# Rotary attention in a six-stage decoder kernel: scores, maxima and exponential one head further ahead, projections one slot earlier

## The chip, the cores and the metric

The kernel runs on one core of one Trainium2 chip. Time is the device time of one execution in microseconds, from a program of six stages that follow one another. The engines are TensorE (PE, matrix products and transposes), VectorE (DVE), ScalarE (ACT), GpSimd (POOL) and SyncE (SP, which issues the transfers here).

## What is computed

The reference is a decoder of two layers on x of shape 8 x 256 x 256 (8 sequences, 256 rows, width 256). The change lies in the fourth stage, the rotary attention with 32 query heads of width 64 on 8 key heads:

```python
q = apply_rope((x @ Wq.T + bq) as [B, 32, S, 64]);  k = apply_rope((x @ Wk.T + bk) as [B, 8, S, 64])
v = (x @ Wv.T + bv) as [B, 8, S, 64]
scores = einsum('bkgsd,bktd->bkgst', qg, k) * SCALE * key_weights
scores = where(causal, scores, -inf)
a = softmax(scores);  o = einsum('bkgst,bktd->bkgsd', a, v)
x = _layernorm(x + (o @ Wo.T + bo))
```

Products run in float16 parts: a value is split into a high and a low part, and three products of parts stand for one.

## The kernel before

The stage is `rotary_stage` (L2110). Every engine runs one loop over m from FIRST to LAST (L2192); I call pass m of an engine its slot m. Head m is the m-th of 256 (8 sequences of 32 heads). The order within a slot is written out by hand, and engines meet only by semaphores, so an engine may be ahead of or behind another.

For head m, what follows one another is: scores (PE, `scores`, L2384, into one of two PSUM banks), maxima (DVE, `maxima`, L2551, mask, negated maximum, copy to one of four buffers), exponential (ACT, `exp`, L2472, two instructions and the row sums), three transposes of the probabilities (PE, `turn_probs`, L2393, into one of two PSUM banks TB), high part (ACT, `probs_hi`, L2480), low part (DVE, `probs_lo`, L2556, which empties the bank), product with the values (PE, `mix`, L2409). Transposes of head m wait for the exponential of head m and for the low part of head m-2.

Four heads make a group. Its outputs are scaled by DVE in slots 2, 6, 10, ... (`outputs`, L2564 and L2569), split by POOL one slot later (`split_outputs`, L2299 and L2301), turned by a transfer issued by SP one slot later (`turn_outputs`, L2234), and multiplied with Wo by PE three and four slots after that, in slots that are 3 and 0 modulo 4 (`output`, L2424).

The projections of the next sequence are cut in 13 tiles (x transposed, then keys and values of both row halves, then eight query tiles), and `slot_of` (L2186) says in which slot PE does each (`project`, L2342, L2344, L2357). They share one PSUM bank, PB, so a tile waits until the tile before has been read. Before, they lie in slots 9 (x), 11 (keys), 13 (values), 16 (keys), 18 (values), 21, 23, 26, 28, 31, 1, 4 and 6 (queries), modulo 32. One slot after PE, DVE rotates a key or query tile (`rotate`, L2537, L2541), and for x and values ACT casts a high part (L2447, L2452) and DVE makes the low part (L2520, L2526); POOL adds the two halves of a rotation (`sum_parts`, L2277) in the same slot, ACT casts it one slot later, and POOL makes the low part (`low_part`, L2290, L2287) two slots later. SP turns it four slots after PE. The normalisation of the last sequence stands beside all that, in slots 9 (residual, L2578), 10 (statistics, L2585 to L2592) and 12 (normalised, L2598) of DVE, and in slot 11 of POOL, which raises the variance to the power -1/2 (L200).

Of the kernel before, what the change touches and what calls it, by code (L numbers as in the profile page):

```python
# [26 lines left out]
B = 8  # L27
# [2082 lines left out]
def rotary_stage(k, x_in, x_out, wq, bq, wk, bk, wv, bv, wo, bo, key_w, cos_in, sin_in):  # L2110

    nc, ps, ident = k.nc, k.ps, k.ident
    NH, NKV, HD = 32, 8, 64
# [69 lines left out]
    first_turn = lambda t: 2 * rank[t] if tiles[t][0] == "k" else rank[t] + ST  # L2183
    turns_done = lambda i, x: 16 * ((NTURN * i + x) // SPLITS + 1)

    slot_of = [NH * t // NT - 23 for t in range(NT)]  # L2186
    tile_in_slot = {n % NH: t for t, n in enumerate(slot_of)}
    TWO_BANKS = 9
    SCB, PB, YB, TB, OB = (0, 1), 2, 3, (4, 5), (6, 7)
# [4 lines left out]
    def tile_at(m, kinds):  # L2194
        t = tile_in_slot.get(m % NH)
        if t is None or tiles[t][0] not in kinds:
            return None
        i = (m - slot_of[t]) // NH
        return (i, t) if 0 <= i < B else None
# [4 lines left out]
    with nc.Block() as block:  # L2204
        @block.sync
        def _(sp):
# [41 lines left out]
            w(bo_s[:], bo.partition_broadcast(P), wo_loaded)  # L2248
            w(wo_in.rearrange("p (q n) -> p q n", q=OT), wo.rearrange("(q p) n -> p q n", p=P), wo_loaded)
            for m in range(FIRST, LAST):  # L2250
                if tile_at(m - 4, "k"):
                    i, t = tile_at(m - 4, "k")
                    turn(i, t, 0)
                    turn(i, t, 1)
                if tile_at(m - 4, "q"):
                    i, t = tile_at(m - 4, "q")
                    turn(i, t, 0)
                if m >= 8 and m % G == 0 and (m - 8) // G < B * GROUPS:
                    turn_outputs((m - 8) // G)
                if sequence_at(m, -3) is not None and m // NH + 2 < B:  # L2260
                    load(m // NH + 2)
                if sequence_at(m, NH + 15) is not None:
                    s.store_x(sp, sequence_at(m, NH + 15))
# [6 lines left out]
        def _(pool):  # L2270
# [51 lines left out]
            for m in range(FIRST, LAST):  # L2322
                if tile_at(m - 1, "qk"):
                    sum_parts(*tile_at(m - 1, "qk"))
                if tile_at(m - 3, "qk"):
                    low_part(*tile_at(m - 3, "qk"))
                if m >= 7 and (m - 7) % G == 0 and (m - 7) // G < B * GROUPS:
                    split_outputs((m - 7) // G)
                if m == -5:
                    pool.wait_ge(wo_loaded, WO_ALL)  # L2330
                    keep_x(0)
                if sequence_at(m, 12) is not None and m // NH + 1 < B:
                    keep_x(m // NH + 1)
                if sequence_at(m, NH + RES_LAG + 1) is not None:
                    s.norm_pool(pool, sequence_at(m, NH + RES_LAG + 1))

        @block.tensor
        def _(pe):
# [92 lines left out]
            for m in range(FIRST, LAST):  # L2431
                if 0 <= m < HEADS:
                    turn_probs(m)
                if 0 <= m + 2 < HEADS:
                    scores(m + 2)
                if 0 <= m - 2 < HEADS:
                    mix(m - 2)
                if m >= OUT_LAG and (m - OUT_LAG) % G < ST and (m - OUT_LAG) // G < B * GROUPS:
                    output((m - OUT_LAG) // G, (m - OUT_LAG) % G)
                if tile_at(m, "xkvq"):  # L2440
                    project(*tile_at(m, "xkvq"))

        @block.scalar
        def _(act):
# [31 lines left out]
            def probs_hi(m):  # L2476
                if m >= 4:
                    act.wait_ge(o_ps, m - 3)
                act.wait_ge(t_ps, m + 1)
                act.activation(pT[m % 4][0][:], ps[:, TB[m % 2], 0:W3], ACT.Copy, scale=PSCALE).then_inc(p_hi, 1)  # L2480
# [14 lines left out]
            act.wait_ge(const_ready, 1)  # L2495
            act.activation(bias_hi[:, 0:2 * KVW], kvb_in, ACT.Copy, scale=second[:]).then_inc(b_hi, 1)
            for m in range(FIRST, LAST):
                if 0 <= m + 1 < HEADS:
                    exp(m + 1)
                if 0 <= m < HEADS:  # L2500
                    probs_hi(m)
                if tile_at(m - 1, "x"):
                    turned_x(tile_at(m - 1, "x")[0])
                if m in (-21, -16, -11, -6):
                    query_weights_hi((m + 21) // 5)
                if m == -20:
                    act.wait_ge(qb_weighed, 1)
                    act.activation(bias_hi[:, 2 * KVW:], qb_in, ACT.Copy, scale=second[:]).then_inc(b_hi, 1)
                if tile_at(m - 1, "v"):
                    values(*tile_at(m - 1, "v"))  # L2510
                if tile_at(m - 2, "qk"):
                    high_part(*tile_at(m - 2, "qk"))
                if m in (1, 3, 5, 7):
                    output_weights_hi(m // 2)

        @block.vector
        def _(dve):
# [128 lines left out]
            for m in range(FIRST, LAST):  # L2646
                if 0 <= m - 1 < HEADS:
                    probs_lo(m - 1)
                if tile_at(m - 1, "qk"):
                    rotate(*tile_at(m - 1, "qk"))  # L2650
                if 0 <= m + 2 < HEADS:
                    maxima(m + 2)
                if m >= 6 and (m - 6) % G == 0 and (m - 6) // G < B * GROUPS:
                    outputs((m - 6) // G)
                if tile_at(m - 1, "x") and m >= 0:
                    turned_x(tile_at(m - 1, "x")[0])
                if tile_at(m - 1, "v"):
                    values(*tile_at(m - 1, "v"))
                if m in (-17, -12, -7, -3):
                    a = (-17, -12, -7, -3).index(m)  # L2660
                    query_weights_lo(a)
                    if a + 1 < QUARTERS:
                        query_weights(a + 1)
                    if a == 0:
                        bias_parts(2 * KVW, 2 * KVW + OW, qb_in, 2)
# [424 lines left out]
```

## Time and profile before

| what | us |
|---|---|
| time, median of 3 runs (3271.48 to 3277.26) | 3273.78 |
| the profiled execution's own time | 3280.93 |
| its span, first to last instruction | 3279.2 |
| PE busy in the span | 2883.2 |
| DVE busy | 2264.7 |
| POOL busy | 1867.9 |
| ACT busy | 1812.3 |

The mean granted TensorE clock of the span is 0.960. The rotary stage takes about 620 us of it: the scores of head 0 start at 2374.95, the transposes of head 0 at 2379.78, and the heads end at about 2930. Busy shares over the whole span mix six stages with different limits, so the rows further down are read from this stage alone. In the timeline a line has the start, the duration, the engine, the line of the kernel and what it writes and reads; an idle time before it and what ended it stand in brackets.

### The profile page before, as it was taken

How to read it: one execution, taken by the hardware profiler on the slowest of the kernel's cores; microseconds unless marked ns; L12 is line 12 of the kernel's file. 1: busy time of each engine (PE TensorE's matmuls, PEld its weight loads, DVE VectorE, ACT ScalarE, POOL GpSimd, SP SyncE). 2: the span in 40 equal slices, each digit the busy share in tenths (PEclk: the TensorE clock that was granted, in tenths of full speed). 3: DMA queues.
4: the chain of work that ended last, by engine and by line, in shares of the span. 5: the costliest groups of instructions: out<-in, count | busy, mean ns of one | idle time of the engine just before them, and what ended most of it. 6: DMA issues, size and time to landing. Idle time of an engine off the chain costs nothing. (4 is left out here: it accounts for less than half of the span.)

```text
span 3279.2 us, 65100 instructions
## 1 busy us (share of the span) xinstructions
PE 2883.2 (88%) x21844; PEld 2019.7 (62%) x21844; DVE 2264.7 (69%) x6594; ACT 1812.3 (55%) x4159; POOL 1867.9 (57%) x1779
## 2 busy tenths in 40 slices
PE   7779989989989989989989989959589899978979
PEld 6636756756756756756756756736266666655666
DVE  4567767767767767767767767736688888875656
ACT  5446546546546546546546545534277677755544
POOL 0057667667667667667657756710356556547720
PEclk8899999999999999999999999979899999999979
DMA  1136626526526527627526526520344544435510
GB/s 42 34 106 123 108 47 129 107 48 129 104 48 130 104 45 133 104 46 134 100 46 134 101 45 116 96 56 30 104 74 82 85 85 82 82 80 197 169 63 27
DMA packets 794454, 293.14 MB, mean 89 GB/s; under 512 B 721024, under 2 KB 768648, under 8 KB 793868
## 3 DMA queue, kind: packets, MB, share of 16 engines
q1 hardware_dynamic: 794126, 288.98, 43.3%
q8 instruction: 179, 2.93, 0.4%
q14 instruction: 149, 1.22, 0.1%
HBM read 100.13 MB, written 12.58 MB: 34 GB/s over the span
## 5 line engine op out<-in xcount | busy, mean ns | idle before, releaser
L984 PE MATMUL ps<-cross_pT_sb,cross_v_sb 128*128 128x256 f16 (+1 forms) x4992 | 711.6, 273 | 52.7 <-DVE cross_pT_sb L1240 52.6
L1108 ACT ACTIVATE cross_sc_sb<-cross_sc_sb,cross_nmx_sb 128x1024 f32<-128x1024 f32 (+1 forms) x512 | 493.5, 964 | 204.3 <-DVE cross_nmx_sb L1265 202.0
L984 PEld LDWEIGHTS ps<-cross_pT_sb,cross_v_sb 128*128 128x128 f16 (+1 forms) x4992 | 471.6, 98 | 182.3 <-DVE cross_pT_sb L1240 66.5
L830 POOL TENSOR_TENSOR cross_stage_sb<-cross_sc_sb,cross_stage_sb 128x1024 f16<-128x1024 f32 x256 | 546.0, 2133 | 20.6
L828 POOL CAST cross_stage_sb<-cross_sc_sb 128x1024 f16<-128x1024 f32 x256 | 265.6, 1038 | 416.8 <-ACT cross_sc_sb L1108 415.6
L1260 DVE CUSTOM_DVE_ANT_0 cross_sc_sb<-ps,cross_mask_sb,cross_nm_sb 128x512 f32<-128x512 f32 (+1 forms) x768 | 452.1, 589 | 64.9 <-PE ps L948 63.8
L1240 DVE TENSOR_TENSOR cross_pT_sb<-ps,cross_pT_sb 128x512 f16<-128x512 f32 (+1 forms) x512 | 249.2, 487 | 160.7 <-ACT cross_pT_sb L1091 160.7
L948 PE MATMUL ps<-cross_kT_lo_sb,cross_qT_hi_sb 128*128 128x512 f16 (+1 forms) x1024 | 341.9, 334 | 0.0
L948 PE MATMUL ps<-cross_kT_hi_sb,cross_qT_hi_sb 128*128 128x512 f16 (+1 forms) x1024 | 340.3, 334 | 1.2 <-DVE cross_nm_sb L1260 1.2
L948 PE MATMUL ps<-cross_kT_hi_sb,cross_qT_lo_sb 128*128 128x512 f16 (+1 forms) x1024 | 340.8, 333 | 0.0
L1091 ACT CAST cross_pT_sb<-ps 128x512 f16<-128x512 f32 (+1 forms) x512 | 212.9, 416 | 165.4 <-PE ps L957 165.3
L2472 ACT ACTIVATE rotary_sc_sb<-rotary_sc_sb,rotary_nm_sb 128x128 f32<-128x128 f32 (+1 forms) x512 | 228.0, 447 | 98.7 <-DVE rotary_nm_sb L2551 98.6
L957 PE MATMUL ps<-ident,cross_sc_sb 128*128 128x128 f32 (+1 forms) x1280 | 223.8, 273 | 10.7 <-DVE cross_v_sb L1232 10.1
L2277 POOL TENSOR_TENSOR rotary_rot_sb<-rotary_byc_sb,rotary_bys_sb 128x512 f32<-128x512 f32 x80 | 102.9, 1286 | 205.0 <-DVE rotary_bys_sb L2541 205.0
L1260 DVE CUSTOM_DVE_ANT_0 cross_sc_sb<-ps,cross_mask_sb 128x512 f32<-128x512 f32 x256 | 176.9, 691 | 48.3 <-PE ps L948 42.4
L957 PEld LDWEIGHTS ps<-ident,cross_sc_sb 128*128 128x128 f32 (+1 forms) x1280 | 159.7, 140 | 78.7 <-issue 20.4
L809 POOL TENSOR_TENSOR cross_rr_sb<-cross_rr_sb,neg_half 128x4 f32<-128x4 f32 x168 | 174.1, 1036 | 14.0
L2393 PE MATMUL ps<-ident,rotary_sc_sb 128*128 128x128 f32 x768 | 137.3, 288 | 37.7 <-ACT rotary_sc_sb L2472 19.5
L2551 DVE CUSTOM_DVE_ANT_0 rotary_sc_sb<-ps,rotary_cm_sb 128x128 f32<-128x128 f32 (+1 forms) x512 | 161.1, 352 | 6.8 <-PE ps L2384 6.0
L948 PEld LDWEIGHTS ps<-cross_kT_hi_sb,cross_qT_lo_sb 128*128 128x128 f16 x1024 | 100.7, 98 | 91.3 <-issue 0.7
L2556 DVE SCALAR_TENSOR_TENSOR rotary_pT_lo_sb<-ps,rotary_pT_hi_sb 128x384 f16<-128x384 f32 x256 | 141.4, 552 | 19.2 <-ACT rotary_pT_hi_sb L2480 18.7
L2480 ACT ACTIVATE rotary_pT_hi_sb<-ps 128x384 f16<-128x384 f32 x256 | 121.7, 475 | 53.0 <-PE ps L2393 51.7
(417 smaller groups left out, 7359.8 us busy)
## 6 DMA issues: line engine op xcount, KB each, us to landing
cross_bq_sb<-x_bq SPq DMA_DIRECT2D x64, 256.0 KB, 3.6
memory_c_in_sb<-ctxT SPq DMA_DIRECT2D x8, 1601.0 KB, 6.8
cross_mask_sb<-mask SPq DMA_DIRECT2D x48, 256.0 KB, 3.0
memory_v_in_sb<-ctx SPq DMA_DIRECT2D x8, 1536.0 KB
cross_c_in_sb<-ctxT SPq DMA_DIRECT2D x21, 512.0 KB, 5.4
cross_pT_sb<-cross_stage_sb SPq DMA_TRANSPOSE x512, 3.2
rows<-gla_xo_sb SPq DMA_DIRECT2D x8, 256.0 KB, 2.1
cross_v_sb<-x_wq SPq DMA_DIRECT2D x4, 512.0 KB, 8.7
```

The source lines that it names most:

```text
L809: pool.tensor_tensor(rr[0:m, x % 4, :], rr[0:m, x % 4, :], k.neg_half[0:m, 0:NKV], ALU.pow)\
L828: pool.tensor_copy(hi, p).then_inc(split_hi, 1)
L830: pool.tensor_tensor(lo, p, hi, ALU.subtract).then_inc(split_lo, 1)
L948: last = pe.matmul(out[:, 0:w], qT[u % 2][q][:, (n % G) * P:(n % G + 1) * P], kT[kk][:, g, e0:e0 + w], start=q + kk == 0, stop=q == 1)
L957: last = pe.transpose(t_bank(x)[0:rows[e], (e % G) * P:(e % G + 1) * P], sc[n % 3][:, e * P:e * P + rows[e]], ident[:])
L984: last = pe.matmul(ps[:, OB[m % 2], 0:2 * P], v[vv][0:rows[e], e, g * HD:(g + 1) * HD], pT(m % 2, pp, e)[0:rows[e]].rearrange("p g s -> p ...
L1091: act.copy(pT_p[m % 2][0][0:r, G * j - DT:G * j - DT + ne, n % 2, :], t_bank(x)[0:r, 0:ne * P].rearrange("p (e s) -> p e s", e=ne)).then_i ...
L1108: act.activation(piece, piece, ACT.Exp, bias=nmx[:, n % 3:n % 3 + 1], scale=-1.0, accum_out=sums[:, n, part:part + 1]).then_inc(exp_done i ...
L1240: dve.tensor_tensor(lo, t_bank(x)[0:r, 0:ne * P].rearrange("p (e s) -> p e s", e=ne), hi, ALU.subtract)\
L1260: dve.tensor_tensor_reduce(sc[n % 3][:, e0:e0 + w], s_bank(x)[:, 0:w], mask[:, e0:e0 + w], -1.0, 3.0e38 if c == 0 else nm[:, n % 3, c - 1: ...
L2472: last = act.activation(part, part, ACT.Exp, bias=nm[:, m % 4, st:st + 1], scale=-1.0, accum_out=sums[:, n, st:st + 1])
L2551: dve.tensor_tensor_reduce(sc[m % 4][:, a:b], ps[:, SCB[m % 2], a:b], cm[:, a:b], -SCALE, 3.0e38, ALU.add, ALU.min, nm[:, m % 4, st:st + 1 ...
```

## The change

Five things move; no operation is added or removed.

- PE computes the scores of head m+3 in slot m (before m+2), DVE the maxima of m+3 (before m+2), ACT the exponential of m+2 (before m+1).
- ACT does the high part of head m in front of the exponential of its slot, not behind it.
- All 13 tiles lie one slot earlier against the heads, in slots 8 (x), 10, 12, 15, 17, 20, 22, 25, 27, 30, 0, 3 and 5 modulo 32, and with them the one-time preparation of weights. Group outputs, residual, statistics, normalisation and POOL's power keep their slots.
- SP issues the turning of a group's outputs in front of that of a tile of the same slot.
- Since FIRST is `slot_of[0]`, the loops have one more pass.

```diff
-    slot_of = [NH * t // NT - 23 for t in range(NT)]
+    slot_of = [NH * t // NT - 24 for t in range(NT)]
...
             for m in range(FIRST, LAST):
+                if m >= 8 and m % G == 0 and (m - 8) // G < B * GROUPS:
+                    turn_outputs((m - 8) // G)
                 if tile_at(m - 4, "k"):
...
-                if m >= 8 and m % G == 0 and (m - 8) // G < B * GROUPS:
-                    turn_outputs((m - 8) // G)
...
-                if 0 <= m + 2 < HEADS:
-                    scores(m + 2)
+                if 0 <= m + 3 < HEADS:
+                    scores(m + 3)
...
-                if 0 <= m + 1 < HEADS:
-                    exp(m + 1)
                 if 0 <= m < HEADS:
                     probs_hi(m)
+                if 0 <= m + 2 < HEADS:
+                    exp(m + 2)
...
-                if 0 <= m + 2 < HEADS:
-                    maxima(m + 2)
+                if 0 <= m + 3 < HEADS:
+                    maxima(m + 3)
```

The numbers -5, (-21, -16, -11, -6), -20 and (-17, -12, -7, -3), at which the first x is kept and the query weights are prepared, each become one less.

**POOL, slots 11 and 12 of a sequence.** L2299 and L2301 are the split of a group's outputs, L200 the power for the normalisation, L2277 the sum of a rotated key tile, L2308 the kept x, L2287 the keys' low part. Before:

```order
L2299 CAST rotary_o_split_sb<-rotary_o_sb 128x512
L2301 TENSOR_TENSOR rotary_o_split_sb<-rotary_o_sb,rotary_o_split_sb 128x512
L200 TENSOR_TENSOR rotary_rstd_sb<-rotary_ve_sb,neg_half 128x2
L2277 TENSOR_TENSOR rotary_rot_sb<-rotary_byc_sb,rotary_bys_sb 128x512
L2308 TENSOR_TENSOR rotary_xr_sb<-rotary_xb_sb,rotary_bo_sb 128x512
```

and now:

```order
L2277 TENSOR_TENSOR rotary_rot_sb<-rotary_byc_sb,rotary_bys_sb 128x512
L2299 CAST rotary_o_split_sb<-rotary_o_sb 128x512
L2301 TENSOR_TENSOR rotary_o_split_sb<-rotary_o_sb,rotary_o_split_sb 128x512
L200 TENSOR_TENSOR rotary_rstd_sb<-rotary_ve_sb,neg_half 128x2
L2308 TENSOR_TENSOR rotary_xr_sb<-rotary_xb_sb,rotary_bo_sb 128x512
```

The sum of the keys' rotation has moved from behind the power to the front of the split.

**ACT, the x tile.** L2480 is the high part of a head's probabilities, L2472 the exponential in its two pieces, L2447 the cast of the transposed x. Before:

```order
L2472 ACTIVATE rotary_sc_sb,rotary_sums_sb<-rotary_sc_sb,rotary_nm_sb 128x128
L2472 ACTIVATE rotary_sc_sb,rotary_sums_sb<-rotary_sc_sb,rotary_nm_sb 128x256
L2480 ACTIVATE rotary_pT_hi_sb<-ps 128x384
L2447 CAST rotary_xT_sb<-ps 128x512
L2472 ACTIVATE rotary_sc_sb,rotary_sums_sb<-rotary_sc_sb,rotary_nm_sb 128x128
```

and now:

```order
L2480 ACTIVATE rotary_pT_hi_sb<-ps 128x384
L2472 ACTIVATE rotary_sc_sb,rotary_sums_sb<-rotary_sc_sb,rotary_nm_sb 128x128
L2472 ACTIVATE rotary_sc_sb,rotary_sums_sb<-rotary_sc_sb,rotary_nm_sb 128x256
L2447 CAST rotary_xT_sb<-ps 128x512
L2480 ACTIVATE rotary_pT_hi_sb<-ps 128x384
```

High parts and exponentials alternate as before; the tile's cast now stands behind an exponential and in front of a high part.

**DVE, the second values tile of a sequence.** L2564 and L2569 are a group's outputs, L2526 the low half of the values, L2556 the low part of a head's probabilities, L2551 the maxima. Before:

```order
L2564 RECIPROCAL rotary_rs_sb<-rotary_sums_sb 128x8
L2569 SCALAR_TENSOR_TENSOR rotary_o_sb<-ps,rotary_rs_sb 128x512
L2556 SCALAR_TENSOR_TENSOR rotary_pT_lo_sb<-ps,rotary_pT_hi_sb 128x384
L2551 ISA rotary_sc_sb,rotary_nm_sb<-ps,rotary_cm_sb 128x128
L2551 ISA rotary_nm_sb 128x1
L2551 ISA rotary_sc_sb,rotary_nm_sb<-ps,rotary_cm_sb 128x256
L2551 ISA rotary_nm_sb 128x1
L2526 SCALAR_TENSOR_TENSOR rotary_v_sb<-ps,rotary_v_sb 128x512
L2556 SCALAR_TENSOR_TENSOR rotary_pT_lo_sb<-ps,rotary_pT_hi_sb 128x384
```

and now:

```order
L2564 RECIPROCAL rotary_rs_sb<-rotary_sums_sb 128x8
L2569 SCALAR_TENSOR_TENSOR rotary_o_sb<-ps,rotary_rs_sb 128x512
L2526 SCALAR_TENSOR_TENSOR rotary_v_sb<-ps,rotary_v_sb 128x512
L2556 SCALAR_TENSOR_TENSOR rotary_pT_lo_sb<-ps,rotary_pT_hi_sb 128x384
L2551 ISA rotary_sc_sb,rotary_nm_sb<-ps,rotary_cm_sb 128x128
```

The values' half has moved into the slot of the group's outputs.

## Rows read from the trace of the kernel before

**Rows 1.** Busy time by stretch: stretch, length, PE, PEld, DVE, ACT, POOL, clock, DMA

```profile
2519.87:2589.20 69.33, 63.88 (x696) 46.33 (x697) 60.22 (x218) 50.25 (x174) 41.89 (x39) 1.00 0.48 86
2589.20:2662.71 73.51, 65.52 (x697) 46.69 (x697) 60.22 (x218) 50.26 (x174) 41.90 (x39) 0.98 0.50 80
...
sum 422.92, PE 386.64 PEld 278.98 DVE 361.30 ACT 301.54 POOL 251.41; mean PE 64.44 PEld 46.50 DVE 60.22 ACT 50.26 POOL 41.90
```

**Rows 2.** Groups by line, 2395 to 2930: busy, mean ns, idle before

```profile
L2393 PE MATMUL ps<-ident,rotary_sc_sb 128*128 128x128 f32 x748 | 132.7, 286 | 35.0 <-ACT rotary_sc_sb L2472 19.2 <-DVE rotary_pT_lo_sb L2556 14.9
```

**Rows 3.** Timeline, slots 27 to 31: start, duration, engine, line

```profile
2511.87 0.55 PE L2393 MATMUL ps<-ident,rotary_sc_sb 128*128 128x128 f32 x3
...
2513.50 0.49 PE L2393 MATMUL ps<-ident,rotary_sc_sb 128*128 128x128 f32 x3
...
2516.78 0.55 PE L2393 MATMUL ps<-ident,rotary_sc_sb 128*128 128x128 f32 x3
2516.89 0.69 DVE L2537 TENSOR_TENSOR rotary_byc_sb<-ps,rotary_cos_sb 128x512 f32<-128x512 f32 x1 [1.02 <-PE ps L2344]
...
2517.76 0.53 PE L2393 MATMUL ps<-ident,rotary_sc_sb 128*128 128x128 f32 x3
...
2518.16 0.28 DVE L2551 CUSTOM_DVE_ANT_0 rotary_sc_sb<-ps,rotary_cm_sb 128x128 f32<-128x128 f32 x1
...
2518.71 0.55 DVE L2556 SCALAR_TENSOR_TENSOR rotary_pT_lo_sb<-ps,rotary_pT_hi_sb 128x384 f16<-128x384 f32 x1
2518.83 0.40 ACT L2472 ACTIVATE rotary_sc_sb<-rotary_sc_sb,rotary_nm_sb 128x128 f32<-128x128 f32 x1 [0.91 <-DVE rotary_nm_sb L2551]
...
2519.87 0.55 PE L2393 MATMUL ps<-ident,rotary_sc_sb 128*128 128x128 f32 x3 [0.99 <-ACT rotary_sc_sb L2472]
```

**Rows 4.** Timeline, a slot with a group's outputs on DVE

```profile
2528.84 0.28 DVE L2551 CUSTOM_DVE_ANT_0 rotary_sc_sb<-ps,rotary_cm_sb 128x128 f32<-128x128 f32 x1
...
2530.23 0.55 DVE L2556 SCALAR_TENSOR_TENSOR rotary_pT_lo_sb<-ps,rotary_pT_hi_sb 128x384 f16<-128x384 f32 x1
...
2530.92 0.52 PE L2393 MATMUL ps<-ident,rotary_sc_sb 128*128 128x128 f32 x3 [0.71 <-DVE rotary_pT_lo_sb L2556]
```

**Rows 5.** Timeline, slot 10: the x tile's cast and half, then statistics

```profile
2543.22 0.55 PE L2393 MATMUL ps<-ident,rotary_sc_sb 128*128 128x128 f32 x3 [0.16 <-ACT rotary_sc_sb L2472]
...
2544.69 0.58 ACT L2447 CAST rotary_xT_sb<-ps 128x512 f16<-128x512 f32 x1
...
2545.54 0.68 DVE L2520 TENSOR_TENSOR rotary_xT_sb<-ps,rotary_xT_sb 128x512 f16<-128x512 f32 x1
...
2547.47 0.55 DVE L2556 SCALAR_TENSOR_TENSOR rotary_pT_lo_sb<-ps,rotary_pT_hi_sb 128x384 f16<-128x384 f32 x1
```

**Rows 6.** Timeline, slot 19: the second values tile

```profile
2495.37 0.55 PE L2393 MATMUL ps<-ident,rotary_sc_sb 128*128 128x128 f32 x3
...
2497.24 0.58 ACT L2452 ACTIVATE rotary_v_sb<-ps 128x512 f16<-128x512 f32 x1
...
2497.85 0.69 DVE L2526 SCALAR_TENSOR_TENSOR rotary_v_sb<-ps,rotary_v_sb 128x512 f16<-128x512 f32 x1 [0.93 <-ACT rotary_v_sb L2452]
```

**Rows 7.** Timeline, POOL's slots 7 to 11 and what waits for them

```profile
2539.91 1.28 POOL L2277 TENSOR_TENSOR rotary_rot_sb<-rotary_byc_sb,rotary_bys_sb 128x512 f32<-128x512 f32 x1 [2.86 <-DVE rotary_bys_sb L2541]
...
2542.24 0.62 POOL L2299 CAST rotary_o_split_sb<-rotary_o_sb 128x512 f16<-128x512 f32 x1
...
2542.94 1.16 POOL L2301 TENSOR_TENSOR rotary_o_split_sb<-rotary_o_sb,rotary_o_split_sb 128x512 f16<-128x512 f32 x1
...
2546.91 0.28 PE L2424 MATMUL ps<-rotary_wo_hi_sb,rotary_oT_sb 128*128 128x256 f16 x1 [1.29 <-DMA rotary_oT_sb<-rotary_o_split_sb]
...
2547.64 0.71 POOL L200 TENSOR_TENSOR rotary_rstd_sb<-rotary_ve_sb,neg_half 128x2 f32<-128x2 f32 x1
...
2551.21 2.32 DVE L2598 TENSOR_SCALAR rotary_xo_sb<-rotary_z_sb,rotary_mv_sb,rotary_rstd_sb 128x256 f32<-128x256 f32 x2
```

**Rows 8.** Busy time by stretch, after a wait of 3.83 us on PE

```profile
2620.00:2621.00 1.00, 1.00 (x4) 0.45 (x3) 0.00 (x0) 0.00 (x0) 0.00 (x0) 0.50 0.00 0
```

More of the change, by code:

```diff
@@ L2328, in _ @@
                     split_outputs((m - 7) // G)
-                if m == -5:
+                if m == -6:
                     pool.wait_ge(wo_loaded, WO_ALL)
@@ L2497, in _ @@
             for m in range(FIRST, LAST):
-                if 0 <= m + 1 < HEADS:
-                    exp(m + 1)
                 if 0 <= m < HEADS:
                     probs_hi(m)
+                if 0 <= m + 2 < HEADS:
+                    exp(m + 2)
                 if tile_at(m - 1, "x"):
                     turned_x(tile_at(m - 1, "x")[0])
-                if m in (-21, -16, -11, -6):
-                    query_weights_hi((m + 21) // 5)
-                if m == -20:
+                if m in (-22, -17, -12, -7):
+                    query_weights_hi((m + 22) // 5)
+                if m == -21:
                     act.wait_ge(qb_weighed, 1)
@@ L2658, in _ @@
                     values(*tile_at(m - 1, "v"))
-                if m in (-17, -12, -7, -3):
-                    a = (-17, -12, -7, -3).index(m)
+                if m in (-18, -13, -8, -4):
+                    a = (-18, -13, -8, -4).index(m)
                     query_weights_lo(a)
```

## The prediction

> **What bounds the kernel now.** I read the views in this order: the busy time by stretch, to find the stage's period and what fills it; the groups by line, for what TensorE (PE) waits for; then the timeline of a few microseconds at each kind of wait. The stage runs at a steady period of 69.3 us for 32 heads [rows 1]. In one, PE is busy 63.9 us, VectorE (DVE) 60.2, ScalarE (ACT) 50.3. So PE sets the pace, DVE is only 3.7 us behind it, and nearly all that a reordering could win is PE's idle 5.4 us a period. Of the idle time in front of the probability transposes (35.0 us in 535), ACT's exponential ends 19.2 and DVE's low part 14.9 [rows 2]. The rest of PE's idle time is mainly one wait a period for the turned outputs, 1.29 us in most [rows 7].
>
> I call slot m what each engine does in pass m, by its place modulo 32. PE's slot is 0.98 us plain, 1.63 with half an output product and about 3.3 with a projection besides (a projection adds 1.65) [rows 3]. A slot that takes longer is late. Summed over one period of before, the slots are late by 6.8 us: slots 3 (0.85), 8 to 10 (0.8), 11 (1.5), 13 to 15 (1.6), 20, 25 (0.5 each), 30 (1.1). That leaves 62.5 us of work.
>
> **What releases a head's transposes, before.** Let a projection end at time P, which is when the next slot starts. DVE starts rotating at P+0.11 and its maxima 1.27 later, at P+1.38; the low part follows 0.55 after, and the exponential 0.67 after the maxima [rows 3]. The third transposes after P need both. The exponential frees them 1.04 after its start: P+3.09 [rows 3]. The low part, which empties their PSUM bank, frees them 0.69 after its start [rows 4]: P+2.62. Where DVE also has a group's outputs in that slot, the low part comes 1.39 instead of 0.55 after the maxima [rows 4], and frees them at P+3.46. PE itself needs 1.96 us for two plain slots and 2.61 if one has an output half.
>
> **Part 1: scores, maxima and exponential one head further ahead.** The exponential's need moves one head later, so P+3.09 no longer counts; the low part's P+2.62 (P+3.46) stays, as it hangs on transposes, not on scores. On ACT the order of exponentials and high parts is the same as before, since "one ahead, in front" and "two ahead, behind" give one sequence; only other work moves against it. Saved are the lates of slots 25, 30 and 8 to 10: 0.5+1.1+0.8 = 2.4 us a period.
>
> **Part 2: tiles one slot earlier against the heads.** The outputs (DVE in slots 2, 6, ..., PE in slots 0 and 3 modulo 4, GpSimd (POOL) in 3 modulo 4) and the residual, statistics and normalisation (DVE slots 9, 10, 12, POOL's power 11) stay. Tiles move to PE slots 8 (x), 10 and 15 (keys), 12 and 17 (values), 20, 22, 25, 27, 30, 0, 3, 5 (queries). This makes new meetings:
> After slot 0 two plain slots follow (before: one had an output), so transposes 3 are late 2.62-1.96 = 0.7. After slot 5 DVE has outputs: transposes 8 are late 3.46-2.61 = 0.85. Together about the 0.85 of slot 3 before and 0.7 more.
> Values of slot 17: PE's product ends at P, ACT's cast comes at P+1.87 behind an exponential and a high part, DVE's low half at P+2.48 [rows 6]; 0.61 later the probabilities' low part, 0.69 later PE: P+3.78. Before, two output slots stood in between (3.26, late 0.5); now one is plain (2.61): late 1.2, so +0.7.
> x tile: before, ACT's cast came 1.47 after P, DVE's half at P+2.32, and PE may project the keys 0.82 later [rows 5]; an output slot and the wait for turned outputs hid it. Now the cast stands behind the exponential, as the values' does: P+2.48, release P+3.30, and PE gets there after two plain slots: late 1.35.
> Turned outputs: the late group before had the rotated sum and a query's low part in front of its split on POOL, 2.33 us from the sum to the split, 0.70 and then 3.97 to PE's product [rows 7], 7.0 in all. That meeting moves from slot 7 to 23; there the rotation starts about 0.6 us into the slot, behind a low part that outputs held up, and ends 1.27 later, so the product is ready 8.9 us after slot 23 begins and PE wants it at 1.63+1.63+2.63+0.98+0.98 = 7.85 us: late 1.0 in slot 27 instead of 1.5 in slot 11. Issuing the outputs' transposes ahead of a query's on SyncE meets only slots 24 and 4; queries have over four slots to their scores, so it costs nothing, and if that cover were gone it costs one issue, 1.3 us.
>
> **Part 3: the power behind the rotated sum.** This is the dear one. The keys' rotation now runs in DVE slot 11, and POOL's slot 11 reads: sum, split of the outputs, power. Before, the power had no sum in front of it; it ran at 2547.64 and the normalisation at 2551.21 found it done [rows 7]. Now: from the start of DVE's rotation 1.43 to the sum, 1.23 for it, 0.70+1.16 for the split, 0.71 for the power and 0.1 to hand over: 5.3 us until DVE may normalise [rows 7]. DVE itself gets there after 1.27 (rotation), 0.55, 0.46 and 0.55 (maxima, low part, maxima) = 2.8 us. So DVE stands 2.5 us, and behind it stand the low part of head 12, all later maxima, and so PE's transposes 14.
> Is DVE on PE's path there? From its x half to the low part before the rotation it has 1.93 us with statistics [rows 5], residual 0.6, low part 0.47 and maxima with outputs 1.39: 4.4 us. Then transposes 12 are late 1.0. Counted from slot 9: x half at 2.5, low part 10 at 6.9, rotation at 7.4, normalisation at 12.7, low part 12 at 15.0, transposes 14 at 15.7, where PE is ready at 11.9: late 3.8. Behind it the first values' half makes 15 late by 0.65.
>
> **The sum.** Late in a period: 0.7+0.85 (3, 8), 1.35+1.0+3.8+0.65 (10 to 15), 1.2 (20), 1.0 (27) = 10.6 against 6.8: +3.8 us. With sequence normalisation and new keys together there are six periods: +23. PE idle for 3.8 us has a second price. In the 73.51 us period it waited 3.83 us and the clock then stood at 0.50 (1.2 GHz) for over 2 us [rows 8]; PE's busy time rose from 63.88 to 65.52 [rows 1], 1.6 us. Part of it falls into slots that wait for DVE anyway; I take 1.0, bounds 0 and 1.6: +6 (0 to 10). The first period has no statistics: its new lates (x, values) and its saved exponential waits about cancel, -3 to +3. The start gets one more scores product, +0.3; the last period, without tiles, gains about 0.2 in four heads, -1.5. Sum +28 (+15 to +40). The profiled execution took 3280.93 us, span 3279.2; 3309 by it. The median of the runs shown is 3273.78, and since the change is a difference I put it there: **3302 us**.
>
> The Trainium skill, in "TensorE: Matmul & The Clock Gate", Part 1, says that the half clock is the resting state and that activity lifts it, so an idle PE falls back. By that each of the six waits pays in full, 1.6 us, and the sum would be 3306; by the row alone, and with what waiting hides, 3302.
>
> **Rivals.**
> *The lookahead wins.* DVE's stall falls into slack, the power finds its turn, and only the saved exponential waits count: 2.4 us in seven periods and 2 at the end, 3255 us. For it: 19.2 us of PE's idle time end with the exponential [rows 2]. Against: DVE is busy 60.2 of 69.3 and has no slack in slots 9 to 13. The Trainium skill, "Perfetto Trace Analysis", Optimization Strategy, tells one to find the gaps of the busiest engine and make what ends them start sooner; that is this change, and taken alone it gives this rival. 12%.
> *The power is not late enough.* Everything else as above but part 3's 2.5 us: late 8.1, +1.3 a period, no slow clock: +8, 3281 us. It decides if the sum starts over 2 us earlier than I have it. 10%.
> *No difference*: the exponential's waits turn into the low part's and the rest cancels, 3274 us. 6%.
> *The waits meet disturbed DMAs.* Two periods of before had 2.8 and 3.8 us in place of 1.29. If more do, with the clock behind them, +45 and more: 3320 us. 7%.
> My forecast: 65%.
>
> **The numbers.** About 0.2% (6.5 us) can be told from no change. Faster holds the first rival, 12%; same 8% (no difference and the cheap end of the second); slower 80%. The range 3274 to 3319 leaves out the first rival, half of the third and part of the last.
>
> **What would show it.** In the profile after: the period between like heads 73 to 75 us; normalisation (L2598) waiting some 2.5 us for the power (L200) six times; the transposes' idle time by ACT nearly gone and that by DVE's low part up from 14.9 to about 45; the first key product waiting for x's half (L2520) about 1.3 us a period; the granted clock falling about slot 14. Wrong if the normalisation finds its power ready, or if DVE's idle time in slots 9 to 13 stays nought.

## The result and the profile after

The changed kernel takes 3308.83 us (median of 4 runs, 3306.46 to 3311.53) against 3274.20 for the kernel before on the same chip (4 runs, 3271.48 to 3277.26). The ratio is 1.0106, 95% interval 1.0088 to 1.0123: slower by 34.6 us. The forecast was 3302, range 3274 to 3319, with slower at 0.80. The profiled execution took 3306.46 us, span 3304.7.

The busy time by stretch for the six periods that answer to [rows 1] (from the transposes of a head to those of the like head one sequence later: length, then busy PE, PEld, DVE, ACT, POOL, granted clock, share of the DMA engines, GB/s):

```profile
2446.49:2522.83 76.34, 66.05 (x702) 48.25 (x699) 60.32 (x218) 50.07 (x174) 41.74 (x38) 0.96 0.43 77
2522.83:2601.16 78.33, 66.95 (x703) 48.67 (x699) 60.38 (x218) 50.08 (x174) 41.71 (x38) 0.93 0.42 75
...
2679.80:2754.97 75.17, 65.39 (x702) 48.14 (x699) 60.37 (x218) 50.06 (x174) 41.70 (x38) 0.95 0.40 78
...
sum 462.14, PE 397.88 PEld 290.49 DVE 362.14 ACT 300.43 POOL 250.30; mean PE 66.31 PEld 48.41 DVE 60.36 ACT 50.07 POOL 41.72
```

DVE, ACT and POOL do the same work as in [rows 1]. The six periods are 462.14 - 422.92 = 39.2 us longer, 6.5 each. Of that PE's busy time holds (397.88 - 386.64) / 6 = 1.9, the same matmuls at a lower clock, and the rest is PE standing still. The kernel before has two of its six periods lengthened by late turned outputs (73.51 us [rows 1] and 72.07), the changed kernel three (78.2 to 78.6), so the others compare better: 75.2 to 76.3 against 69.3, 6.3 us each.

The waits of the stage, 2385 to 2960 (who waited for what: us in total, times, longest), and the transposes' row of the groups by line, which answers to [rows 2]:

```profile
PE ps L2393 <- DVE rotary_pT_lo_sb L2556: 46.2, 30, 4.6
...
DVE rotary_xo_sb L2598 <- POOL rotary_rstd_sb L200: 13.6, 6, 2.3
PE ps L2393 <- ACT rotary_sc_sb L2472: 9.9, 9, 1.7
PE ps L2342 <- DVE rotary_xT_sb L2520: 8.1, 7, 1.2
```

```profile
L2393 PE MATMUL ps<-ident,rotary_sc_sb 128*128 128x128 f32 x744 | 135.6, 293 | 56.6 <-DVE rotary_pT_lo_sb L2556 46.2 <-ACT rotary_sc_sb L2472 9.9
```

The normalisation waits six times for the power, the key product seven times for x's half, and of the transposes' idle time the exponential's share has gone from 19.2 to 9.9 while the low part's has gone from 14.9 to 46.2. The place of it in the timeline, slots 11 to 14 (start, duration, engine, line), which answers to [rows 7]:

```profile
2546.08 1.27 POOL L2277 TENSOR_TENSOR rotary_rot_sb<-rotary_byc_sb,rotary_bys_sb 128x512 f32<-128x512 f32 x1 [7.19 <-DVE rotary_bys_sb L2541]
...
2547.99 1.16 POOL L2301 TENSOR_TENSOR rotary_o_split_sb<-rotary_o_sb,rotary_o_split_sb 128x512 f16<-128x512 f32 x1
...
2549.10 0.71 POOL L200 TENSOR_TENSOR rotary_rstd_sb<-rotary_ve_sb,neg_half 128x2 f32<-128x2 f32 x1
...
2549.79 1.25 POOL L2308 TENSOR_TENSOR rotary_xr_sb<-rotary_xb_sb,rotary_bo_sb 128x512 f32<-128x512 f32 x1
2549.85 3.48 DVE L2598 TENSOR_SCALAR rotary_xo_sb<-rotary_z_sb,rotary_mv_sb,rotary_rstd_sb 128x256 f32<-128x256 f32 x2 [2.27 <-POOL rotary_rstd_sb L200]
...
2551.01 2.16 POOL L2287 TENSOR_TENSOR rotary_split_sb<-rotary_rot_sb,rotary_split_sb 128x1024 f16<-128x1024 f32 x1
2553.25 0.55 DVE L2556 SCALAR_TENSOR_TENSOR rotary_pT_lo_sb<-ps,rotary_pT_hi_sb 128x384 f16<-128x384 f32 x1
2553.94 0.87 PE L2393 MATMUL ps<-ident,rotary_sc_sb 128*128 128x128 f32 x3 [4.60 <-DVE rotary_pT_lo_sb L2556]
```

Sum, split, power, as forecast; DVE stands 2.27 us. But the normalisation behind it then takes 3.48 us, where it took 2.32 [rows 7]. The forecast had no term for that. Its two instructions have a second kind of wait inside their own duration: they end at 2553.33, 0.16 after POOL's low part of the keys ends at 2553.17.

### The profile page after: what moved, and what is told of

Read it like the earlier page. It is cut to its first block and busy times, and to the rows that moved or that the text cites. A ratio compares the mean times of both kernels' runs of the same rounds, so it can differ in the third digit from the quotient of the medians.

```text
span 3304.7 us, 65100 instructions
## 1 busy us (share of the span) xinstructions
PE 2884.1 (87%) x21844; PEld 2027.3 (61%) x21844; DVE 2262.2 (68%) x6594; ACT 1809.6 (55%) x4159; POOL 1865.6 (56%) x1779
## 5 line engine op out<-in xcount | busy, mean ns | idle before, releaser
L2277 POOL TENSOR_TENSOR rotary_rot_sb<-rotary_byc_sb,rotary_bys_sb 128x512 f32<-128x512 f32 x80 | 102.7, 1283 | 225.0 <-DVE rotary_bys_sb L2541 224.7
L2472 ACT ACTIVATE rotary_sc_sb<-rotary_sc_sb,rotary_nm_sb 128x128 f32<-128x128 f32 (+1 forms) x512 | 226.1, 446 | 3.9 <-DVE rotary_nm_sb L2551 3.9
L2480 ACT ACTIVATE rotary_pT_hi_sb<-ps 128x384 f16<-128x384 f32 x256 | 124.6, 487 | 187.5 <-PE ps L2393 187.0
L2551 DVE CUSTOM_DVE_ANT_0 rotary_sc_sb<-ps,rotary_cm_sb 128x128 f32<-128x128 f32 (+1 forms) x512 | 160.9, 351 | 26.0 <-PE ps L2384 24.4
L1232 DVE SCALAR_TENSOR_TENSOR cross_v_sb<-ps,cross_v_sb 128x512 f16<-128x512 f32 (+1 forms) x104 | 71.8, 690 | 112.3 <-ACT cross_v_sb L1079 112.3
```

Of the source, the lines that this page charges most:

```text
L2472: last = act.activation(part, part, ACT.Exp, bias=nm[:, m % 4, st:st + 1], scale=-1.0, accum_out=sums[:, n, st:st + 1])
L2551: dve.tensor_tensor_reduce(sc[m % 4][:, a:b], ps[:, SCB[m % 2], a:b], cm[:, a:b], -SCALE, 3.0e38, ALU.add, ALU.min, nm[:, m % 4, st:st + 1 ...
```

## The experiments

Twelve kernels, each timed beside the kernel before; the interval behind a time is that of its ratio to the kernel before. Periods are from one x tile (or key tile) to the next, in the middle of the stage. The length of slot 13 is PE's time from the transposes of head 13 to those of head 14, modulo 32, and so on.

### The power first

```diff
             for m in range(FIRST, LAST):
+                if sequence_at(m, NH + RES_LAG + 1) is not None:
+                    s.norm_pool(pool, sequence_at(m, NH + RES_LAG + 1))
                 if tile_at(m - 1, "qk"):
                     sum_parts(*tile_at(m - 1, "qk"))
...
-                if sequence_at(m, NH + RES_LAG + 1) is not None:
-                    s.norm_pool(pool, sequence_at(m, NH + RES_LAG + 1))
```

> The changed kernel with POOL's power (L200) put at the front of its slot 11, ahead of the rotated key sum and the outputs' split; nothing else moves. Theory (part 3): the 2.3 us that the normalisation waits for the power, six times, are gone, DVE reaches the maxima and low part of slots 12 and 13 that much sooner, PE's transposes 14 wait 2.3 instead of 4.6 us, and where the clock no longer falls behind them another 1 to 1.6 us a period is saved: 6 x 2.3 to 6 x 3.9, 3285 to 3295 us. Rival (DVE was late in slots 9 to 13 by its own work and the wait only filled what would be idle): 3305 to 3309, with the normalisation's wait gone all the same.

Measured: 3274.18 us, ratio to before 1.0003 (0.9993 to 1.0014). Putting one instruction of 0.7 us first makes up for the whole loss of the change, which is more than was expected of it (3285 to 3295). Its timeline at the same place:

```profile
2541.02 0.71 POOL L200 TENSOR_TENSOR rotary_rstd_sb<-rotary_ve_sb,neg_half 128x2 f32<-128x2 f32 x1 [5.48 <-DVE rotary_ve_sb L2592]
...
2544.14 1.80 DVE L2598 TENSOR_SCALAR rotary_xo_sb<-rotary_z_sb,rotary_mv_sb,rotary_rstd_sb 128x256 f32<-128x256 f32 x2
2544.64 1.16 POOL L2301 TENSOR_TENSOR rotary_o_split_sb<-rotary_o_sb,rotary_o_split_sb 128x512 f16<-128x512 f32 x1
...
2546.56 0.52 PE L2393 MATMUL ps<-ident,rotary_sc_sb 128*128 128x128 f32 x3 [0.57 <-DVE rotary_pT_lo_sb L2556]
```

The normalisation shrank from 3.48 to 1.80 as well, and again ended 0.14 after an instruction of POOL (2544.64 + 1.16 = 2545.80). Slot 13 fell from 5.73 to 1.71 us: 2.3 for the wait and 1.7 for the shorter normalisation. Slot 15 fell from between 4.65 and 5.27 to 3.31, while slot 14 rose from 1.80 to 2.11, since transposes 15 now wait 1.0 us for the exponential, which a late PE found ready; the clock's share is the net of the two, 1.2 us in the mean. Over six periods that makes 31 us in the two traces; slot 27, where PE waits for turned outputs, was 5.6 shorter besides.

### The casts first

ACT's `turned_x` and `values` between `probs_hi` and `exp`, in the changed kernel:

```diff
                     probs_hi(m)
+                if tile_at(m - 1, "x"):
+                    turned_x(tile_at(m - 1, "x")[0])
+                if tile_at(m - 1, "v"):
+                    values(*tile_at(m - 1, "v"))
                 if 0 <= m + 2 < HEADS:
                     exp(m + 2)
...
-                if tile_at(m - 1, "x"):
-                    turned_x(tile_at(m - 1, "x")[0])
...
-                if tile_at(m - 1, "v"):
-                    values(*tile_at(m - 1, "v"))
```

> The changed kernel with ACT's casts of the x tile and of the values put between the probabilities' high part and the exponential, instead of behind the exponential. Theory (part 2): the first key product's wait for x's half (1.34 us a period, seven periods) and the values' share of the wait of transposes 20 (about 1) go, since the exponential has a whole head to spare: -10 to -17, 3292 to 3299 us. Rival: DVE, not ACT's cast, sets these waits, or what is saved in slot 10 is waited again in slot 14: 3306 to 3311.

Measured: 3298.95 us (ratio 1.0058 to 1.0089), about 10 less than the changed kernel. The key product's wait falls to 1.8 us over six times (0.3 each), and slot 10 from 4.00 to 3.13 us: for the x tile the step stands. The values' share, expected at about 1, did not come: slot 19 only fell from 2.85 to 2.63, and transposes 20 then waited 0.86 us for DVE's low part.

### The lookahead alone, and the rest without it

> The kernel before with the lookahead alone: scores and maxima three heads ahead instead of two, the exponential two ahead and behind the probabilities' high part; tiles, power and SyncE's order as before. Theory (part 1): only the exponential's waits of slots 25, 30 and 8 to 10 go, 2.4 us in seven periods and 1 to 2 us in the last: 3254 to 3262 us. Rival: DVE's maxima further ahead only turn exponential waits into waits for the low part: 3272 to 3276.

> The changed kernel with the lookahead of before (scores and maxima two ahead, exponential one ahead and in front of the high part); the tiles stay one slot earlier, the power behind the rotated sum, SyncE's order as changed. Theory: parts 2 and 3 alone cost what they did plus what the lookahead saved, +35 + 15 to 20: 3322 to 3330 us, with exponential waits back in front of the transposes. Rival: the lookahead brought part of the loss (DVE's further head in slots 9 to 13), so that without it the time is 3300 to 3309.

Measured: the lookahead alone 3268.33 us (0.9967 to 0.9988), a gain of 7 where 12 to 20 were expected; the rest without it 3311.96 us (1.0089 to 1.0125), where 3322 to 3330 were expected, not told apart from the changed kernel. So both theories missed.

In the lookahead alone the undisturbed period went from 69.33 to 68.54. Slots 25, 30 and 8 to 10 are 1.6 us shorter in it and not 2.4: slot 30 gave 0.5 of its 1.1, because transposes 31 still wait for DVE's low part, as the forecast's own rule for two plain slots (P+2.62) has it. The steady wait for turned outputs, 1.29 us in [rows 7], shows where part of that went: the projections and transposes reach the output product sooner, and the outputs are not turned sooner. With the lookahead alone the wait is 0.7 longer, once a period:

```profile
2538.53 0.28 PE L2424 MATMUL ps<-rotary_wo_hi_sb,rotary_oT_sb 128*128 128x256 f16 x1 [1.99 <-DMA rotary_oT_sb<-rotary_o_split_sb]
```

The other kernel does not take away the lookahead alone. With the exponential in front of the high part again, ACT's cast of the x tile stands right behind the high part, and the key product waits 0.3 us instead of 1.2 (slot 10 3.13 us instead of 4.00), as with the casts first, though the tiles lie one slot earlier:

```profile
2549.24 0.39 PE L2342 MATMUL ps<-rotary_wk_hi_sb,rotary_xT_sb 128*128 128x512 f16 x1 [0.30 <-DVE rotary_xT_sb L2520]
```

Slots 2, 24 and 29 are 1.4 us a period longer without the lookahead, but slots 10 and 19 are 1.1 shorter, and slot 27, with its wait for turned outputs, 0.4. So in the changed kernel the exponential's new place on ACT takes back most of what the lookahead gives, and most of the "late 1.35" of the x tile, which the forecast booked to the tiles' new places, belongs to it.

### The power late in the kernel before

```diff
-                if sequence_at(m, NH + RES_LAG + 1) is not None:
-                    s.norm_pool(pool, sequence_at(m, NH + RES_LAG + 1))
+                if sequence_at(m, NH + RES_LAG + 2) is not None:
+                    s.norm_pool(pool, sequence_at(m, NH + RES_LAG + 2))
```

> The kernel before with POOL's power one slot later (12), behind the rotated key sum and the next tile's sum of x and bias; nothing else moves. It makes by hand what part 3 says the change makes by the way. Theory: the normalisation waits some 2 to 2.6 us for the power, six times, and its two halves then run beside POOL's low part of the keys (2.1 us) and get through only where that ends, so PE's transposes 14 wait 3 to 4 us more and run at half clock behind it: +3 to +6 us a period, 3292 to 3310 us. Rival (the loss of the changed kernel comes from the tiles' new places, DVE of before has slack there): within 3 us of before.

Measured: 3296.10 us, ratio 1.0062 (1.0040 to 1.0083), +21.3.

```profile
2548.74 2.53 DVE L2598 TENSOR_SCALAR rotary_xo_sb<-rotary_z_sb,rotary_mv_sb,rotary_rstd_sb 128x256 f32<-128x256 f32 x2 [2.73 <-POOL rotary_rstd_sb L200]
...
2551.88 0.87 PE L2393 MATMUL ps<-ident,rotary_sc_sb 128*128 128x128 f32 x3 [3.55 <-DVE rotary_pT_lo_sb L2556]
```

The wait alone, without any tile moved, makes the chain in the kernel before too: DVE stands, PE stands, and the transposes after it last 0.87 instead of 0.55 (half clock).

### POOL's other work beside the normalisation

```diff
-                if sequence_at(m, 12) is not None and m // NH + 1 < B:
+                if sequence_at(m, 16) is not None and m // NH + 1 < B:
                     keep_x(m // NH + 1)
```

> The changed kernel with POOL's sum of x and bias (L2308, 1.25 us) four slots later (16 instead of 12). The normalisation's two halves (L2598) took 3.48 us together in the changed kernel against 2.31 in the one before and 1.80 with the power first; each seems to end only where an instruction of POOL ends. Theory: the power still comes late (wait of 2.3 us stays), but one POOL instruction less stands beside the halves: 2.3 to 2.6 us instead of 3.48, 0.9 to 1.2 us saved six times, 3300 to 3304 us. Rival (the halves are slow for another reason, their own operands or DVE's queue): 3.4 us as before and 3307 to 3310.

Measured: 3300.03 us (1.0058 to 1.0092), 8.8 less than the changed kernel for one POOL instruction that runs as long as before, in another slot. The normalisation is 0.95 shorter, 5.7 us over six; the rest of the 8.8 is not accounted for, and the kernel's own times lie between 3295.9 and 3307.4.

```profile
2551.80 2.12 POOL L2287 TENSOR_TENSOR rotary_split_sb<-rotary_rot_sb,rotary_split_sb 128x1024 f16<-128x1024 f32 x1
2551.86 2.53 DVE L2598 TENSOR_SCALAR rotary_xo_sb<-rotary_z_sb,rotary_mv_sb,rotary_rstd_sb 128x256 f32<-128x256 f32 x2 [2.29 <-POOL rotary_rstd_sb L200]
```

The wait for the power stayed at 2.29; the first half is now held by the one POOL instruction beside it (to 2553.92), and the second runs free: 2.53 in all.

### All together, then without POOL beside the normalisation

In the changed kernel POOL's split first in its slot, then the power, then the sum; ACT's casts as above. The second kernel moves x and bias to slot 16 besides.

> The changed kernel with three reorderings together: POOL's split of the outputs first in its slot, the power behind it and ahead of the rotated sum; ACT's casts of x and of the values ahead of the exponential. Theory: from 3274 (power first) the casts take 1.1 to 1.7 us a period as they did in the changed kernel, the earlier split takes the 1.25 us wait for turned outputs in slot 27 and part of the longer ones, and the normalisation gives 1.2 to 1.6 back since POOL's sum of x and bias and the keys' low part now lie beside it: 3274 - 10 - 10 + 9, 3258 to 3268 us. Rival (the wait for turned outputs is set by the transfers and not by POOL's order): 3268 to 3274.

> As the run with split, power and casts reordered, and POOL's sum of x and bias four slots later (16). Theory: POOL is idle while DVE normalises in slot 12, the two halves take 0.74 us together instead of 3 or more (they took 0.74 in before's last two sequences, where POOL is idle), and DVE reaches the low part of head 12 over 2 us sooner: 2 to 2.7 us a period less than that run, 3242 to 3254 us. Rival (not POOL but something else slows the halves, or DVE has slack there by now): within 4 us of that run.

Measured: 3266.90 us (0.9967 to 0.9991) and 3253.13 us (0.9910 to 0.9945). The only difference between them is where POOL's 1.25 us lie, and it is worth 13.8 us. The normalisation of the first and of the second:

```profile
2605.34 3.37 DVE L2598 TENSOR_SCALAR rotary_xo_sb<-rotary_z_sb,rotary_mv_sb,rotary_rstd_sb 128x256 f32<-128x256 f32 x2
```

```profile
2611.97 1.27 POOL L2277 TENSOR_TENSOR rotary_rot_sb<-rotary_byc_sb,rotary_bys_sb 128x512 f32<-128x512 f32 x1 [1.01 <-DVE rotary_bys_sb L2541]
...
2613.38 0.73 DVE L2598 TENSOR_SCALAR rotary_xo_sb<-rotary_z_sb,rotary_mv_sb,rotary_rstd_sb 128x256 f32<-128x256 f32 x2
...
2614.47 2.13 POOL L2287 TENSOR_TENSOR rotary_split_sb<-rotary_rot_sb,rotary_split_sb 128x1024 f16<-128x1024 f32 x1 [1.24 <-ACT rotary_split_sb L2463]
```

It begins after POOL's sum has ended (2613.24) and is through before POOL starts again: 0.73 us. In the first kernel transposes 14 waited 2.14 us each time, and behind that slot 15 took 3.31 us in two periods and 4.64 to 4.96 in four, so that only some of these waits had the slow clock behind them. In the second slot 13 is 0.98 us instead of 3.28, and no slot 15 is longer than 3.31. Both kernels have lost the waits for turned outputs, except in the last sequence.

### The lookahead once more, where nothing takes it back

> The 3253 us kernel (split first, power ahead of the sum, casts ahead of the exponential, x and bias summed in slot 16) with the lookahead of before: scores and maxima two ahead, the exponential one ahead and in front of the high part. It asks what the lookahead is worth once neither the power nor the turned outputs stand behind it to take the gain back. Theory after the runs so far (exponential's waits of 0.4 to 0.5 us in three or four slots of a period): +1.1 to +1.5 us a period, 3260 to 3266 us. Rival, part 1 as forecast: +2.4 a period, 3269 to 3272 us. Rival: nothing, as in the changed kernel, within 4 us.

Measured: 3266.82 us (0.9959 to 0.9986), +13.7. Its periods, and those of the kernel with the lookahead:

```profile
2537.49:2607.36 69.87, 63.58 (x697) 46.49 (x697) 59.23 (x218) 50.28 (x175) 41.93 (x38) 1.00 0.51 87
```

```profile
2538.18:2605.84 67.66, 63.14 (x696) 46.46 (x696) 58.33 (x218) 49.84 (x176) 41.87 (x38) 1.00 0.53 89
```

69.87 - 67.66 = 2.2 us a period, close to part 1's 2.4 and above what I had expected after the run with the lookahead alone (1.1 to 1.5 a period, 3260 to 3266). Of the 2.2, 1.4 lie in slots 2, 24 and 29, behind tiles as part 1 has it, and 0.8 in slots 13 and 14, for which it had nothing.

### SyncE's order, and the tiles' place

> The 3253 us kernel with SyncE's order of before: the outputs' transposes issued behind those of keys and queries in the same pass. Theory (part 2): the two meet only in slots 24 and 4 and queries have slots to spare, so within 2 us of 3253. Rival: the outputs' transposes now come behind a query's 1.3 to 2 us and PE waits in slots 27 and 7: +1 to +3 us a period, 3260 to 3274 us.

> The kernel before with the lookahead and the same four reorderings as the 3253 us kernel, so that the tiles' place and SyncE's order are all that separates the two. Theory (part 2: transposes 3, 8, 12, 20 are late by the tiles' new meetings): tiles one slot earlier cost 1.0 to 1.6 us a period even where power, casts and split are mended, so 3240 to 3247 us here. Rival: the tiles' place is neutral once the rest is mended, within 3 us of 3253. Rival: the changed place is the better one, 3257 or more.

> The last kernel (tiles of before, lookahead, four reorderings, 3265 us) with one more line moved: SyncE issues the outputs' transposes ahead of keys' and queries'. Now only the tiles' place separates it from the 3253 us kernel. The run before missed its forecast, and this one tells the two reasons apart. Theory: what held it were 17 waits for turned outputs (30.4 us in all), each behind an issue of 1.23 to 1.33 us for a query; with the outputs first the waits fall from 1.7 to 0.4 us or less, the period to 65.5 to 66.5 us, and the time is 3240 to 3248: the tiles' new place costs 0.8 to 2 us a period. Rival: the place is worth as much as it costs, 3251 to 3256. Rival: the waits come from the transfers, not from the issue ahead, and stay: 3260 to 3266.

Measured: 3268.23 us (0.9967 to 0.9991), 3265.43 us (0.9965 to 0.9989) and 3238.12 us (0.9876 to 0.9909). The first two missed (3251 to 3255 and 3240 to 3247 were expected), for one reason, and the third came 2 us under its range. SyncE issues in order, and an issue takes 1.23 us and more; in the first of the three the outputs' transposes stand behind a query's:

```profile
2643.79 1.23 SPq L2227 DMA_TRANSPOSE rotary_qT_sb<-rotary_split_sb  x1
2645.13 1.28 SPq L2234 DMA_TRANSPOSE rotary_oT_sb<-rotary_o_split_sb  x1
2646.45 2.49 SPq L2227 DMA_TRANSPOSE rotary_qT_sb<-rotary_split_sb  x1
```

and PE waits 0.8 to 2.8 us for them. With the tiles of before PE waits 18 times, 30.8 us in all; with the outputs issued first, four times (all in the last sequence). The waits view of those two kernels, 2385 to 2925:

```profile
PE ps L2424 <- DMA rotary_oT_sb<-rotary_o_split_sb: 30.8, 18, 3.6
```

```profile
PE ps L2424 <- DMA rotary_oT_sb<-rotary_o_split_sb: 4.1, 4, 1.9
```

The last kernel is the fastest, 36 us under before. Its period against the one with the moved tiles, 65.73 to 67.66, is what the tiles' new place costs once all else is mended: 1.9 us a period, 15 us.

```profile
2463.51:2529.24 65.73, 62.98 (x696) 46.36 (x697) 58.19 (x218) 49.77 (x175) 41.84 (x39) 1.00 0.49 90
```

## Why the prediction was right or wrong, point by point

| step, a period unless said | forecast | measured |
|---|---|---|
| period | 73 to 75 | 77.0 in the mean; 75.2 to 76.3 where turned outputs are on time, 78.2 to 78.6 where not |
| lookahead saves | 2.4 | 2.2 where nothing takes it back, 0.8 of it in other slots; 0.8 in the kernel before; about nothing in the changed one |
| transposes 3 / 8 late | 0.7 / 0.85 | 0.7 / 0.9 (slot 2 1.65 us for 0.97, slot 7 2.49 for 1.63) |
| key product waits for x's half | 1.35 | 1.3: 4.00 us for slot 10 against 2.66 plain, 1.2 of it PE's wait |
| transposes 12 late | 1.0 | 0.8 (slot 11 2.43 for 1.63) |
| normalisation waits for the power | 2.5 | 2.3 |
| normalisation itself | as before (2.32) | 3.48 |
| transposes 14 late | 3.8 | 4.75 (slot 13 5.73 for 0.98); PE's wait is 4.6 of it |
| slow clock behind it | 1.0 (0 to 1.6) | slot 15 1.3 to 2.0 longer, slots 14 and 15 together 1.0 to 1.7, 1.2 in the mean |
| transposes 20 late | 1.2 | 1.2 (slot 19 2.85 for 1.63) |
| turned outputs, slot 27 | 1.0 late | 1.25 late in three periods, over 4 with the clock in three |
| SyncE's order | costs nothing | not undone alone in the changed kernel, so not shown there; a gain of 15 us where POOL splits first |

**Part 3 was right in its mechanism and mis-sized.** The term "late 3.8" was 4.75: the wait came as forecast (2.3 for 2.5), but the sum took the normalisation at its length of before. I treated that as the instruction's own length, while it was POOL's. Putting the power first gave back all 34.6 us, where part 3 with its clock stood at (2.5 + 1.0) x 6 = 21. A period holds 2.3 for the wait, 1.7 for the normalisation (3.48 - 1.80) and 1.2 for the clock, 5.2 in all, times six 31; most of the remainder is slot 27, 5.6 us in the two traces. Against the kernel before the missing term is 3.48 - 2.32 = 1.2 us a period, 7 us in all. The six periods came out 39.2 us longer where the sum had 29, and the time only 34.6: about 4.6 us were gained outside them, where the sum had 1.2. So that 34.6 lies near 28 is in part two misses that offset each other.

**Parts 1 and 2 together** were forecast at +8 and came out at nothing: with the power first the kernel stands at 3274.18. That is the rival "the power is not late enough", 3281 by my sum, made by hand. Its undisturbed period is 70.1 us against 69.3, +0.8 where the sum had +1.3, and the first period (72.97 from x tile to x tile, before 74.76) and the last are shorter. The missing 0.5 is POOL's again: with the power first the normalisation takes 1.80 us, 0.5 less than the 2.32 of before, so that this kernel is not quite parts 1 and 2 alone; with the old length the period would be some 70.6 us, an estimate from these figures, and the sum's +1.3. So the late slots were sized well, and in the rest of the 8 us the first and last periods and the disturbed transfers have their part.

**The half clock** was forecast at 1.0, the row of before at 1.6 (the clock of before stood at 0.50 for 3.4 us there, of which [rows 8] shows one). Directly behind the wait (stretch of the changed kernel, columns as above):

```profile
2554.60:2556.60 2.00, 2.00 (x19) 1.81 (x18) 1.89 (x8) 1.36 (x5) 0.00 (x0) 0.50 1.02 251
2556.60:2558.60 2.00, 2.00 (x20) 1.57 (x18) 1.86 (x7) 1.36 (x5) 1.48 (x2) 0.51 0.00 0
2558.60:2560.40 1.80, 1.80 (x9) 0.67 (x7) 0.00 (x0) 0.00 (x0) 0.28 (x1) 1.00 0.17 40
```

After 4.6 us of rest PE runs over four us at 1.2 GHz and then at 2.4, and so after each of the six waits. The Trainium skill's "TensorE: Matmul & The Clock Gate", Part 1, says that the throttled clock is the default and that activity releases it; the trace agrees in that PE came back at the low level each time. Slot 15 took 4.65 to 5.27 us in all six periods instead of 3.31, 1.3 to 2.0 each, and slot 14 is 0.3 shorter than with the power first, because PE no longer meets the 1.0 us wait for the exponential there. That leaves 1.2 in the mean: the discount from 1.6 was about right, though the cover was a wait for ACT, where the forecast had named DVE. Where PE rested 2.14 us (split, power and casts together) four of six periods paid.

**The lookahead's rival** was wrong for the reason given, DVE has no slack in slots 9 to 13. "Saves 2.4" met 2.2 in one kernel, partly by luck, since 0.8 of it lies in slots 13 and 14. In the kernel before 1.6 came in the slots named, of which 0.7 us a period went into the wait for turned outputs, and only 7 us of some 17 reached the end. The forecast did not couple the two, and in the changed kernel it did not set the lookahead's new order on ACT against its gain.

**The disturbed transfers** (given 7%) came too, but hardly more than before. In three of six periods PE waited 2.5 to 3.0 us for turned outputs instead of 1.1, and the product behind ran at half clock:

```profile
2664.80 0.39 PE L2424 MATMUL ps<-rotary_wo_hi_sb,rotary_oT_sb 128*128 128x256 f16 x1 [3.03 <-DMA rotary_oT_sb<-rotary_o_split_sb]
```

What held these transfers isn't settled. The outputs' transposes were issued at the same point of the program; in the good periods the product began 2.8 us after the issue, in the bad ones 4.2 to 4.7. A query's transposes were issued right behind in both. With the split first on POOL the waits are gone since the issue comes earlier, which hides the question and doesn't answer it. The three long periods are some 2 to 3 us longer than the others, 8 in all. But the kernel before had two such periods, 7 us in all, and so had the one with the power first (slot 27 at 7.71 and 5.45 us instead of 4.6), so that little of it can be put down to the change.

## What to carry to other kernels

Before moving work, write down for each in-order queue (POOL and the issuing engine, not only the busy ones) what now stands ahead of each short instruction that a busy engine waits for, and put that short one first. And where one and the same DVE instruction shows several lengths in the traces, compare its end with the ends of POOL's instructions: if they go together, take its length with POOL idle as its cost and the rest as a wait for POOL, which changes whenever POOL's work beside it does. A gain in front of a wait that hangs on something else is only moved, so mend that wait first and measure again.

## What the runs showed of the hardware

DVE's `tensor_scalar` of 128x256 float32 takes 0.41 us (0.73 for two in a row) with POOL idle. Beside POOL each of the two can be held until 0.14 to 0.16 us after a POOL instruction ends. The same pair took 1.80, 2.32, 3.37 and 3.48 us where both were held, and 1.35 and 2.53 us where only the first was and the second took 0.40, by which POOL instructions (0.62, 1.16, 1.25, 1.28, 2.13 us) lay there. In the profile it looks like a long instruction, not like a wait: no releaser is shown and DVE counts as busy. The Trainium skill, "SBUF — State Buffer", "SBUF: two separate sides", says that DVE and GpSimd share a port pair, and that a DVE instruction in a two-port performance mode (or with two SBUF inputs) and a GpSimd instruction exclude each other for a whole instruction. The traces agree, with the numbers above, though none of them shows in which mode an instruction runs; the forecast did not weigh that rule, and with it the 3.48 could have been estimated from POOL's order, 1.25 us for x and bias and then 2.13 for the keys' low part.

It does not hold for all that DVE does. The small `tensor_scalar` of the variance (128x2) took 0.17 us with POOL idle and 0.36 and 0.96 beside it, but the statistics, which read SBUF in float32 too, kept 0.41 us for each half beside POOL (here POOL's L2299 and L2301 run from 2545.69 to 2547.53, kernel before):

```profile
2546.14 0.74 DVE L2585 BATCH_NORM_STATS2 rotary_bn_sb<-rotary_z_sb 128x6 f32<-128x256 f32 x2
```

The maxima and the low part, which read PSUM, kept their lengths as well, 0.54 to 0.56 us for the low part in every trace.

On SyncE an issue of a transposing transfer took 1.23 us in most cases and up to 3.0, and the next one stood behind it. Its place in the order was worth 27 us in one kernel and 15 in another.
